# First attention layer: a batch's output projection moved into the next batch's first six heads, weight sums moved under the projections

**Profile.** How to read it: one execution, slowest core, us unless ns; L and a number is a source line. 1 busy time by engine, 2 the same in 40 slices (tenths; PEclk the granted TensorE clock), 3 DMA queues, 4 the chain that set the end, 5 groups by cost and what they waited for, 6 DMA issues and landing times. The chain is left out here.

```text
span 2515.3 us, 39272 instructions
## 1 busy us (share of the span) xinstructions
PE 2202.8 (88%) x12094; PEld 1827.4 (73%) x12095; DVE 1410.5 (56%) x3122; ACT 1038.5 (41%) x2327; POOL 405.3 (16%) x491
## 2 busy tenths in 40 slices
PE   5787787489998769999999999999699899999995
PEld 4565665367776657888888888888478688788784
DVE  3645546577775557777687777777552422422421
ACT  3745738144443444444444444444421322422421
POOL 0100101243431220000000000000106122322321
PEclk8889898789999889999999999999899899999998
DMA  5131321300000001011000100000312543533434
GB/s 175 43 71 29 92 52 46 134 1 0 0 0 17 24 26 30 22 35 30 17 25 21 34 19 28 25 22 9 105 72 49 142 107 58 154 58 56 105 57 100
DMA packets 60827, 131.36 MB, mean 52 GB/s; under 512 B 16224, under 2 KB 18784, under 8 KB 57072
## 3 DMA queue, kind: packets, MB, share of 16 engines
q1 hardware_dynamic: 47088, 101.80, 13.7%
q0 software_dynamic: 13632, 28.37, 6.4%
HBM read 83.17 MB, written 27.11 MB: 44 GB/s over the span
## 5 line engine op out<-in xcount | busy, mean ns | idle before, releaser
L2437 PE MATMUL e_psum<-e_w_hi,e_xt_hi 128*128 (+1 forms) x464 | 187.5, 404 | 14.3 <-DVE e_w_lo L2356 7.2
L2437 PE MATMUL e_psum<-e_w_hi,e_xt_lo 128*128 (+1 forms) x464 | 182.9, 394 | 0.0
L2437 PE MATMUL e_psum<-e_w_lo,e_xt_hi 128*128 (+1 forms) x464 | 182.6, 393 | 0.0
L364 DVE CUSTOM_DVE_ANT_0 a_masked<-a_psum,a_mask 128x256 f32<-128x256 f32 (+3 forms) x256 | 115.0, 486 | 105.5 <-PE a_psum L476 96.3
L1509 ACT ACTIVATE d_probs<-d_probs,d_low 128x128 f32<-128x128 f32 (+3 forms) x256 | 142.3, 556 | 75.4 <-DVE d_low L1597 75.3
L1626 DVE SCALAR_TENSOR_TENSOR x_res<-d_psum,d_rinv,x_res 128x512 f32<-128x512 f32 x256 | 172.7, 737 | 1.1 <-PE d_psum L1644 1.1
L488 PE MATMUL a_psum<-ident,a_probs 128*128 128x128 f32 x640 | 97.0, 307 | 64.2 <-DVE a_probs_t L379 36.0
L309 ACT ACTIVATE a_probs<-a_masked,a_low 128x256 f32<-128x256 f32 (+3 forms) x256 | 140.4, 561 | 8.9 <-DVE a_low L364 8.9
L2415 DVE TENSOR_TENSOR e_product<-e_gated,e_psum 128x512 f32<-128x512 f32 x54 | 37.1, 687 | 186.2 <-PE e_psum L2437 186.2
L2042 POOL MEMSET e_minus_half<- 128x4 f32 x1 | 0.1, 102 | 864.9 <-POOLq L68 864.9
L488 PEld LDWEIGHTS a_psum<-ident,a_probs 128*128 128x128 f32 x640 | 83.1, 159 | 76.9 <-ACT a_probs_t L285 48.2
(11 more groups left out here) (338 smaller groups left out, 6394.1 us busy)
## 6 DMA issues: line engine op xcount, KB each, us to landing
e_raw<-d_weights_dram SPq DMA_DIRECT2D x24, 1024.0 KB, 7.1
head_raw<-c_heads_dram SPq DMA_DIRECT2D x16, 768.0 KB, 4.3
a_q_stack<-a_qk_hi SPq DMA_DIRECT2D x32, 256.0 KB, 3.7
a_xn<-b_weights_dram SPq DMA_DIRECT2D x8, 1024.0 KB, 7.2
b_raw<-b_weights_dram SPq DMA_DIRECT2D x8, 1024.0 KB, 4.9
a_q_stack<-a_qk_lo SPq DMA_DIRECT2D x16, 256.0 KB, 4.4
d_z_even<-d_z_lo SPq DMA_DIRECT2D x64, 64.0 KB, 2.0
d_z_odd<-d_z_lo SPq DMA_DIRECT2D x64, 64.0 KB, 2.0
```

The lines of the kernel that those rows point to most:

```text
L364: dve.tensor_tensor_reduce(masked[:, h % 2, o:o + w], psum[:, bank, c:c + w], mask[:, o:o + w], -(HS ** -0.5), -MASKED, ALU.add, ALU.min, ...
L2437: ins = pe.matmul(out, a, c, start=first and i == 0, stop=last and i == 2)
```

**Timings so far.**

| | before |
|---|---|
| median of 3 runs | 2518.27 us (2514.73 to 2519.19) |
| profiled execution: time, span | 2517.42 us, 2515.3 us |
| mean granted TensorE clock | 0.949 |
| busy over the span: TensorE matmul, VectorE, ScalarE, GpSimd | 88%, 56%, 41%, 16% |
| 51 to 119 us (heads of batch 0): TensorE, VectorE, ScalarE busy; clock | 51.22, 45.21, 54.89 of 68.00 us; 0.84 |
| 119 to 138 us (end of batch 0): the same | 16.68, 8.39, 3.62 of 19.00 us; 0.95 |
| 138 to 159.4 us (projections of batch 1): the same | 19.58, 3.51, 3.58 of 21.40 us; 1.00 |
| 159.4 to 230 us (heads of batch 1): the same | 52.78, 47.77, 55.94 of 70.60 us; 0.90 |
| last probability transpose of the first attention | 438.1 us |

**Reference program.**

```python
# x: (4, 512, 512); 16 heads of 32, 4 groups of key/value heads
def L0_attn(x, Wq, Wk, Wv, Wo):
    q = (x @ Wq.T) -> (b, 4 kv heads, 4 heads each, 512, 32)
    k = (x @ Wk.T) -> (b, 4, 512, 32);  v = (x @ Wv.T) -> (b, 4, 512, 32)
    att = einsum(q, k) / sqrt(32)
    att = where(mask, att, -inf)          # causal, window 256, first 4 keys always seen
    y = einsum(softmax(att), v)
    return y.reshape(b, t, c) @ Wo.T
x = x + L0_attn(layernorm(x), Wq, Wk, Wv, Wo)
# the MLP after it scales ternary weights by gamma = mean(|w|) of w_fc and of w_proj
```

**Modification.** The output projection of a batch is cut into six parts of eight matmuls and issued on TensorE inside the next batch's pipeline steps 0 to 5 (`late_out`), into banks 6 and 7; the last batch keeps its own at the end. VectorE adds the four results to the residual at steps 2, 3, 5 and 6. `y_hi` and `y_lo` get storage of their own. To find room, `probs` becomes the same storage as `masked`, so the exponential is taken in place, and the ring of transposed probabilities has five places instead of six; the mask of head h now waits for the transposes of head h-2, where it waited for that head's exponentials. Layer-norm statistics of the next batch move from step 16 to step 12 and its normalisation from step 17 to 14; its transposes come before the last `mix`. The two weight sums run on ScalarE between the copies of the projections. The first batch is written out ahead of the loop.

```diff
@@ -88,7 +88,7 @@
 PT_OFFSET = [0, 512, 1024, 896]
 
 ROW_ORDER = (1, 0, 2, 3)
-PT_RING = 6
+PT_RING = 5
 R_RING = 8
 
 
@@ -124,7 +124,7 @@
 
         values = sb("a_values", [P, TPB, P])
         masked = sb("a_masked", [P, 2, SCORE_COLS])
-        probs = sb("a_probs", [P, 2, SCORE_COLS])
+        probs = masked
         probs_t = sb("a_probs_t", [P, PT_RING, SCORE_COLS])
 
         w_raw = masked
@@ -137,7 +137,8 @@
         rinv_rows = sb("a_rinv_rows", [P, SEQ])
         y = sb("a_y", [P, SEQ])
 
-        y_hi, y_lo = xt_hi, xt_lo
+        y_hi = sb("a_y_hi", [P, GROUPS, SEQ], F32R)
+        y_lo = sb("a_y_lo", [P, GROUPS, SEQ], F32R)
 
         x_first_loaded = sem("a_x_first_loaded")
         x_rest_loaded = sem("a_x_rest_loaded")
@@ -182,11 +183,20 @@
         V_BANK, Y_BANK, R_BANK = 7, 6, 7
         PRODUCTS = 5 + TPB
 
+        OUT_STEPS, LATE_BANKS = 6, (6, 7, 6, 7)
+        ADD_AT = {2: 0, 3: 1, 5: 2, 6: 3}
+        STATS_AT, NORM_AT = 12, 14
+
         def batches(engine, batch):
 
-            with engine.Fori(0, BATCH - 1) as b:
+            batch(0, True)
+            with engine.Fori(1, BATCH - 1) as b:
                 batch(b, True)
             batch(BATCH - 1, False)
+
+        def has_previous(b):
+
+            return not (isinstance(b, int) and b == 0)
 
         block = ctx.enter_context(nc.Block())
 
@@ -205,7 +215,15 @@
             sp.dma_start(x_res[:, TPB:TILES, :], x[1:BATCH].rearrange("b (t p) n -> p (b t) n", p=P))\
               .then_inc(x_rest_loaded, 16)
             with sp.Fori(0, BATCH) as b:
-
+                def load_piece(j):
+                    if j:
+                        sp.wait_ge(piece_summed, b * 2 + 1)
+                    else:
+                        sp.wait_ge(xn_turned, b * TPB + TPB)
+                    sp.dma_start(flat_xn, next_weights[bass.ds(b * 2 + j, 1)].rearrange("a p n -> p (a n)"))\
+                      .then_inc(piece_loaded, 16)
+
+                load_piece(0)
                 sp.wait_ge(qk_hi_ready, b * 5 + 1)
                 sp.wait_ge(qk_lo_ready, b * 5 + 1)
                 for g in range(GROUPS):
@@ -213,18 +231,11 @@
                     for c, part in enumerate((qk_hi, qk_lo, qk_hi)):
                         sp.dma_start(k_stack[HS * c:HS * c + HS, g, :].bitcast(F32), part[rows, 4, :].bitcast(F32))\
                           .then_inc(k_stacked, 16)
+                load_piece(1)
                 sp.wait_ge(qk_hi_ready, b * 5 + 5)
                 sp.wait_ge(qk_lo_ready, b * 5 + 5)
-                def load_piece(j):
-                    if j:
-                        sp.wait_ge(piece_summed, b * 2 + 1)
-                    sp.dma_start(flat_xn, next_weights[bass.ds(b * 2 + j, 1)].rearrange("a p n -> p (a n)"))\
-                      .then_inc(piece_loaded, 16)
-
                 for g in range(GROUPS):
                     rows = slice(HS * g, HS * g + HS)
-                    if g == 2:
-                        load_piece(0)
                     if g >= 2:
 
                         sp.wait_ge(scores_ready, (b * GROUPS + g - 1) * (PER_GROUP * TPB))
@@ -232,17 +243,18 @@
                         sp.dma_start(q_stack[HS * c:HS * c + HS, g % 2, :, :].bitcast(F32),
                                      part[rows, 0:4, :].bitcast(F32)).then_inc(q_stacked[g], 16)
 
-                load_piece(1)
-
         @block.gpsimd
         def _(pool):
             pool.memset(minus_half[:], -0.5).then_inc(const_ready, 1)
             pool.wait_ge(const_ready, 1)
-            with pool.Fori(0, BATCH) as b:
+
+            def deviation(b):
                 wait_apart(pool, var_ready, b * TPB + TPB)
                 pool.tensor_scalar(ve[:], meanvar[:, :, 1], LN_EPS, None, ALU.add).then_inc(ve_ready, 1)
                 pool.wait_ge(ve_ready, b + 1)
                 pool.tensor_tensor(rstd[:], ve[:], minus_half[:], ALU.pow).then_inc(rstd_ready, 1)
+
+            def batch(b, more):
                 for h in range(HEADS):
                     if h >= R_RING:
 
@@ -251,26 +263,36 @@
                     pool.tensor_scalar(rinv_wide[:, h % R_RING, :, :],
                                        rinv[:, h % 2, :].unsqueeze(2).broadcast_to([P, TPB, HS]), 1.0, None,
                                        ALU.mult).then_inc(rinv_wide_ready, 1)
+                    if more and h == STATS_AT - 1:
+                        deviation(b + 1)
+
+            deviation(0)
+            batches(pool, batch)
 
         @block.scalar
         def _(act):
             for k in range(KD):
                 act.wait_ge(loaded[k], 16 * 4)
                 act.activation(w_hi[:, k, :], w_raw[:, k % 2, :], ACT.Copy).then_inc(weights_hi, 1)
-            def keep_x(b, first=False):
+            def keep_x(b):
                 for t in range(TPB):
                     act.wait_ge(xn_turned, b * TPB + (t + 1))
-                    if not first:
-
-                        act.wait_ge(out_ready, (b - 1) * TPB + (t + 1))
                     act.activation(xt_hi[:, :, P * t:P * t + P], psum[:, t, :].rearrange("p (k n) -> p k n", k=KD),
                                    ACT.Copy).then_inc(xt_hi_ready, 1)
 
             def batch(b, more):
+
+                def sum_piece(n):
+                    act.wait_ge(piece_loaded, b * 32 + 16 * (n + 1))
+                    act.activation(flat_xn, flat_xn, ACT.Abs, accum_out=piece_sum[:, bass.ds(b * 2 + n, 1)])\
+                       .then_inc(piece_summed, 1)
 
                 for n, (slot, bank) in enumerate(zip((4, 0, 1, 2, 3), QK_BANKS)):
                     act.wait_ge(projected, b * PRODUCTS + (n + 1))
                     act.activation(qk_hi[:, slot, :], psum[:, bank, :], ACT.Copy).then_inc(qk_hi_ready, 1)
+                    if n == 1:
+                        sum_piece(0)
+                sum_piece(1)
 
                 act.wait_ge(projected, b * PRODUCTS + PRODUCTS)
                 act.activation(values[:, :, :], psum[:, V_BANK, :].rearrange("p (t n) -> p t n", t=TPB), ACT.Copy)\
@@ -291,6 +313,9 @@
 
                 def keep_y(g):
                     act.wait_ge(y_ready, b * GROUPS + g + 1)
+                    if g == 0 and has_previous(b):
+
+                        act.wait_ge(out_ready, b * TPB)
                     act.activation(y_hi[:, g, :], y[:], ACT.Copy).then_inc(y_hi_ready, 1)
 
                 for s in range(HEADS + 4):
@@ -300,26 +325,19 @@
                     if ends:
                         keep_rinv_rows((s - 3) // PER_GROUP - 1)
                     if s < HEADS:
-                        if s >= 2:
-
-                            act.wait_ge(turned, b * HEADS + s - 1)
                         for n, i in enumerate(ROW_ORDER):
                             act.wait_ge(masked_ready, (b * HEADS + s) * TPB + n + 1)
                             o, w = SCORE_OFFSET[i], P * (i + 1)
                             act.activation(probs[:, s % 2, o:o + w], masked[:, s % 2, o:o + w], ACT.Exp,
                                            bias=low[:, s % 2, i:i + 1], scale=-1.0,
                                            accum_out=rowsum[:, s % 2, i:i + 1]).then_inc(exp_ready, 1)
-                    if s in (6, 12):
-                        n = (6, 12).index(s)
-                        act.wait_ge(piece_loaded, b * 32 + 16 * (n + 1))
-                        act.activation(flat_xn, flat_xn, ACT.Abs, accum_out=piece_sum[:, bass.ds(b * 2 + n, 1)])\
-                           .then_inc(piece_summed, 1)
-                    if ends:
+                    if ends and s < HEADS:
                         keep_y((s - 3) // PER_GROUP - 1)
-                if more:
-                    keep_x(b + 1)
-
-            keep_x(0, True)
+                    if more and s == HEADS + 1:
+                        keep_x(b + 1)
+                keep_y(GROUPS - 1)
+
+            keep_x(0)
             batches(act, batch)
 
         @block.vector
@@ -334,7 +352,7 @@
 
             def normalise_x(b):
                 dve.wait_ge(rstd_ready, b + 1)
-                if not (isinstance(b, int) and b == 0):
+                if has_previous(b):
 
                     dve.wait_ge(piece_summed, b * 2)
                 for t in range(TPB):
@@ -356,7 +374,7 @@
                 def mask_scores(h):
 
                     if h >= 2:
-                        dve.wait_ge(exp_ready, (b * HEADS + h - 1) * TPB)
+                        dve.wait_ge(turned, b * HEADS + h - 1)
                     for n, i in enumerate(ROW_ORDER):
                         wait_apart(dve, scores_ready, (b * HEADS + h) * TPB + (1, 3, 3, 4)[n])
                         bank, c = SCORE_PLACE[i]
@@ -389,9 +407,16 @@
                     dve.tensor_tensor(y_lo[:, g, :], y[:], y_hi[:, g, :].bitcast(F32),
                                       ALU.subtract).then_inc(y_lo_ready, 1)
 
-                for s in range(HEADS + 4):
+                def add_out(b, t, bank):
+                    dve.wait_ge(out_ready, b * TPB + (t + 1))
+                    tile = row(x_res, b * TPB + t)
```

(57 more changed lines are left out.)

**After the run.** The kernel needs nearly the same time, 0.43% more.

| | before | after |
|---|---|---|
| median of 8 runs | 2518.73 us (2513.20 to 2524.68) | 2528.89 us (2523.66 to 2535.01) |
| ratio after to before, 95% interval | | 1.0043 [1.0026, 1.0061] |
| profiled execution: span, mean granted clock | 2515.3 us, 0.949 | 2523.6 us, 0.938 |
| first attention: last residual add | 457.5 us | 484.6 us |
| heads of the four batches, first copy of transposed probabilities to last `rinv_rows` copy, summed | 254.5 us | 318.8 us |

The change made the kernel slower by 10 us. The stage it edits lost 27.1 us: the boundaries gave back 39.4, the heads took 64.3, the rest is its two ends. The stretch with latent attention, which it does not edit, became 21 us shorter.

The account below looks back on a forecast made before the run. The prediction took the batch boundary (TensorE alone) and the head loop (TensorE waiting for VectorE's copy) to set the first attention's time: -42 + 20 + 8 + 3 - 6 = -17 us, so 2501 us, 8 times in 10 between 2478 and 2538.

Parts of the forecast that it names:

- The boundary: Between batches of the first attention: output projection and splits leave the path at three boundaries, saving 3 x 14 = 42 us.
- The head loop: First attention's heads without a mix, twelve a batch: all four mask rows follow the transposes, costing 5 us x 4 = 20 us.
- the weight sum's time: Step 12 of each batch: time the weight sums gave up there, lowering the head loop's cost from 8 to 5 us.
- the late adds: Inside the head loop: four additions, statistics and normalisation, at 0.65 us each and partly hidden, cost some 8 us.
- The strongest way to the other side: Heads: longer waits drop TensorE's clock, 1.1 us more per transpose group, nine heads of four batches, +40 us, 2541 us; slower 0.26.
- The work moved into the heads: Heads: late matmuls, 0.24 us each, eight a step, fit mostly into TensorE's idle time; additions, statistics and normalisation cost some 8 us.
- TensorE's waits for the first queries: First attention: queries that land behind a weight piece cost 3 us.
- a warmer start: First heads, which ran at the lower clock: late matmuls keep the clock up, giving back about 6 us.

**Why the prediction was wrong.**

**The outcome.** The forecast was 2501 us, faster by 17. The measured median is 2528.89 us, slower by 10 (ratio 1.0043 [1.0026, 1.0061]). The main cause: to let the exponential run in place, the change makes VectorE's mask of head h wait for the transposes of head h-2, and on VectorE that mask is queued ahead of the copy for which the next transposes wait. This alone, put into the kernel before, cost 57 us in the first attention (2571.4 against 2514.1 us); taken out of the changed kernel, by a third place for a head's scores so that a mask waits for the transposes of head h-3, it gave back 63.8 us there, and the kernel took 2468.6 us. Moving VectorE's copy ahead of the mask in the changed kernel gave back 47.4 us. That 2528.9 us lies inside the stated range of 2478 to 2538 is luck: an effect that the forecast did not have, 21 us in latent attention, hides as much of the loss.

**The boundary: right.** The prediction took 3 x 14 = 42 us from three boundaries, since the output projection no longer runs alone between two batches. They became 39.4 us shorter, and 42.4 with the third place.

**The head loop: the right mechanism, but the clock was left out of the sum. This is the step that failed.** The prediction saw that all four mask rows now follow the transposes, and priced it at 0.7 us on twelve heads of a batch, less the weight sum's time: 20 us in all, and 34 without that deduction. The heads took 64.3 us more, and 56.6 with the shared storage alone, where the weight sums stay. At the full clock the price was not too low: with the shared storage alone a plain head (one away from a mix) takes 4.08 us, so four heads of a batch that had taken 3.18 lose 0.9 and two that had taken 2.92 lose 1.2, while the head after a mix goes only from 3.94 to 4.08. That is an estimated 24 us in four batches. What the sum put at nothing is TensorE's clock. With the shared storage alone it fell from 0.90 to 0.70 in the heads of batch 1, the heads whose ten transposes ran mostly at the lower level (up to 2.4 us instead of 1.28) went from 14 of 64 to 36, and the transposes of all 64 heads took 121.6 us instead of 97.0, another 25 us. The Trainium skill ("TensorE: Matmul & The Clock Gate", "Part 1: The HAM clock gate") says that the lower rate is the default state and that activity releases it; the trace agrees, with fewer matmuls per microsecond and more of them at 1.2 GHz.

In the changed kernel, with 23 such heads, the transposes take 106.8 us, 10 more than before, and another term was missed: the late adds were priced at 0.65 us each, partly hidden, but the add for which the first mix waits stands behind the waiting mask on VectorE. The first mix steps of three batches take 9.1 to 10.2 us, 13 us more than before in all; with the third place they take 6.8. What is left of the 64.3 us is not split further.

**The strongest way to the other side came in part.** The prediction named the falling clock, 1.1 us on nine heads of each batch, +40 us, and gave slower 0.26. It should have had the larger chance: a step of 4 us holds the same matmuls as one of 3.2, and with nothing but the longer waits the clock fell. But it was not nine heads of a batch that came to the lower level: nine more than before in all four batches together in the changed kernel, 22 with the shared storage alone.

**The work moved into the heads: about as forecast.** With the mask freed by the third place, the heads take 3.5 us more than before in all four batches, with 48 late matmuls and four adds in each of three. The weight sums that left the heads give back 1.9 us a batch (the head at step 12 takes 2.9 us and not 4.8), where the prediction took 3, so the moved work costs about 11 us, against a forecast of 8 for the adds and the normalisation and none for the matmuls. Kernels with the same code in the first attention differ there by up to 6 us, so this is a rough figure. TensorE's waits for the first queries, forecast at 3 us more, grew from 7.3 to 9.3 us in all. The forecast of 6 us given back by a warmer start was half right: in the changed kernel and with the third place the first transposes of batches 1 to 3 do run at the full clock, 1.25 to 1.28 us where two or three groups of a batch took 2.37 before. But the eight late matmuls of each step use the time up: with the third place the first four heads of batch 1 take 14.9 us, against 15.5 before, and those of batches 2 and 3 no less than before.

**What the prediction did not have at all: latent attention, 21 us shorter.** That is why the kernel lost 10 us and not 30. Its code is the same, but the batch written out ahead of the loop and small changes beside it put 290 more VectorE instructions in front of it. A shift by 197 idle memsets, in the kernel before, shortened the stretch from the first attention's last add to the experts by 15 us, and the kernel to 2499.2 us from 2514.1; 59 idle memsets in the changed kernel lengthened it by 11 us. So it is shown that the place of VectorE's code in its instruction stream alone moves latent attention by such amounts. That a shift of 290 alone gives the 21 us is not shown; no run made it. In the kernel before, VectorE stands still in the loop with nothing to wait for that the profile shows; the timeline of VectorE there:

```profile
1139.76 0.69 DVE L1587 TENSOR_TENSOR d_o_lo<-d_psum,d_o_hi 128x512 fp32r<-128x512 f32 x1 [2.32 <-issue]
...
1142.18 0.56 DVE L1597 CUSTOM_DVE_ANT_0 d_probs<-d_psum,d_mask 128x384 f32<-128x384 f32 x1 [1.18 <-issue]
```

and the matching stretch of the changed kernel, where the first shows no wait and the first mask after it waits for TensorE:

```profile
1165.86 0.68 DVE L1640 TENSOR_TENSOR d_o_lo<-d_psum,d_o_hi 128x512 fp32r<-128x512 f32 x1
...
1167.06 0.29 DVE L1650 CUSTOM_DVE_ANT_0 d_probs<-d_psum,d_mask 128x128 f32<-128x128 f32 x1 [0.51 <-PE d_psum L1734]
```

The Trainium skill ("Runtime: NRT & Kernel Launch", "Instruction fetch mechanics") says that a taken branch to code no longer held stalls until it is fetched. The traces agree only in part: the second instruction queue moved 33 packets in latent attention before and 8 in the changed kernel, but 34 with 197 memsets, where the stretch took 15 us less than before. So fetching is a likely mechanism and not a shown one. Which amounts of code are good is open: 185 and 197 memsets gave the same 1346 us, and a shift by a whole 256 instructions was not made. What the other engines' longer code adds was not tried.

**What to carry to other kernels.**

Before two buffers become one, follow the new wait along the queue of the engine that takes it: here it stood ahead of the operation that frees a single-buffered bank, and moving that one operation ahead gave back 47 of 64 us. A step made longer by waiting can also cost TensorE clock, here from 0.90 to 0.70 in a batch's heads, so price it at both levels. When an edit adds or drops code ahead of a loop, compare the untouched stages too: latent attention differed by up to 23 us between builds that leave its code alone.

**What was not expected of the hardware.**

Latent attention repeats to within half a microsecond between builds with the same VectorE layout (801.7 and 802.2 us; 779.2 and 779.0; 785.9 and 786.0, these two twelve memsets apart), and 59 one-column memsets some 1000 us ahead of it, at the start of VectorE's stream, lengthen it by 10.7 us (779.2 to 789.9).
